# Attention and dequantised FFN on eight cores: finer row maxima, split weight write-back, FFN loads on another queue

## Chip, cores, metric

The kernel runs as one program on all 8 cores of one Trainium2 chip. Each core works on its own 2048 of the 16384 tokens and holds copies of all weights; the cores exchange nothing. The metric is device time in microseconds (us) of the slowest core. The profile comes from one execution, and shows one core.

## What is computed

The reference, cut to what matters (zero biases left out here):

```python
xn = layernorm(x)                                  # x: 16384 tokens x 4096
q = einsum('bse,edh->bsdh', xn, Wq)                # 32 heads of 128
k = repeat(einsum('bse,edh->bsdh', xn, Wk), 4)     # 8 heads, each used 4 times
v = repeat(einsum('bse,edh->bsdh', xn, Wv), 4)
scores = einsum('bsdh,bseh->bsde', q, k) / sqrt(128)   # per token: 128 x 128
out = einsum('bsde,bseh->bsdh', softmax(scores, -1), v)
W = dequantize(qweight) * scales + zeros           # 4-bit weights, 4096 x 4096
ffn = xn @ W.T + 2 * (xn @ lora_A.T) @ lora_B.T
x = x + out + ffn
```

The attention is not over tokens. Each token has its own 128 x 128 score matrix between the channels of its heads, so the four q heads that share a k head are added up first, and each score matmul contracts over only 8 rows.

## The kernel before

A core's tokens are worked in four chunks of 512 (index `c`), each in four tiles of 128 tokens (index `m`). A chunk goes through four stages, one after the other:

1. Layer norm: SP loads `xt` (128 x 4096 f32, 2 MB), ACT and DVE compute it, TensorE transposes into `xnT`.
2. QKV: 48 units of weights, 1 MB each in the ring `wring` of three units, are loaded by POOL's queue (L410). TensorE uses two units at a time (a half), for each of the four `m` 16 matmuls (L460). In chunk 0 the load casts from f32 to bf16, and the unit in the ring is also written back to DRAM (`wbq`, `wbk`, `wbv`) by ACT's queue (L427 to L432), one by one, each after a wait on `we`, which TensorE counts up when `m` 0 has used the unit. The later chunks read these bf16 copies. In chunk 0 a load waits both for its ring slot (`wc`) and for a count of writes (`wbk`, L399).
3. Attention: 16 batches of 32 tokens. In each, SP and ACT issue eight small row moves each into `qg_sh` and `k_sh` (L564); phase A is 16 steps (`pin`) of two matmuls into `pAB` (L596), while DVE takes the negated row maximum (L616) of two steps at a time; from step 4 on TensorE waits for the maximum two pairs back (L590). TensorE transposes the maxima, DVE copies them to `Mt_s`, SP moves them into row 8 of `qg_sh` (L650), and phase B computes the scores again with the maximum subtracted (L674), ACT takes exp (L718), TensorE multiplies with v (L691), and DVE divides (L728, L744).
4. FFN: eight blocks of 512 output columns (index `nb`). A block's 4-bit weights come as four loads of 1 MB into the two halves of `qtb` (L799). DVE unpacks in eight steps `r` into the single buffer `dqs` (L823 high bits, L826 low bits), ACT converts each into `wring` (L845), TensorE does two halves of 4 x 16 matmuls (L874). Then for each `m` DVE scales (L896), TensorE adds the low-rank part (L909), DVE adds the residual `xr` (L920), sums (L927) and adds the attention (L938) into `cmbU`, and SP stores it (L945).

The order on each engine is that of the code, written out by hand. On DVE the unpacking of block `nb`+1 stands behind the last L938 of block `nb`. Its first step waits for two loads, and its fifth (`r` = 4) for the other two:

```python
for r in range(8):
    h = r // 2
    e.wait_ge(sem["qtl"].h, qtl0 + 32 * (h // 2 + 1))
```

POOL's queue holds for each block, in this order: the scales `sring` (L783), `bzr` (L790), four `qtb` loads (L799), each of which waits until DVE has used the half that it overwrites (`dqx`), and four `xr` loads of 256 KB (L805), which wait for the last L938 of the block before (`cmb`). SP's queue holds in this stage only the stores.

Of the kernel before, what the change touches and what calls it, by code (L numbers as in the profile page):

```python
# [44 lines left out]
FNB = 8  # L45
# [21 lines left out]
def build_program():  # L67
# [20 lines left out]
    with ExitStack() as ctx:  # L88
# [187 lines left out]
        for c in range(min(NCH, KCHUNKS)):  # L276
# [108 lines left out]
            for ni, (kind, nb) in enumerate(nbeff if KPHASE >= 2 else []):  # L385
# [38 lines left out]
                blk.gpsimd(qkv_gp)  # L424

                if c == 0:
                    def qkv_wb(e, u0=u0, nunits=nunits):  # L427
                        for ug, dst, srcslots in wb_units[u0:u0 + nunits]:
                            e.wait_ge(sem["we"].h, ug + 1)
                            e.dma_start(out=dst, in_=srcslots).then_inc(sem["wbk"].h, 16)  # L430
                            sem["wbk"].v += 16
                    blk.scalar(qkv_wb)  # L432

                banks = [pf0[:, 0:512], pf1[:, 0:512], pAB[:, 0:512], pAB[:, 512:1024]]

# [117 lines left out]
            for b in (range(min(NBAT, KBATCH)) if KPHASE >= 3 else []):  # L553
# [21 lines left out]
                def att_A(e, c=c, b=b, rm_cb=rm_cb, exp_cb=exp_cb, evq_ce=evq_ce):  # L575
                    if KSTAGE < 1:
                        return
                    e.wait_ge(sem["shf"].h, sem["shf"].v)
                    if b == 0:
                        e.wait_ge(sem["evq"].h, evq_ce)  # L580
                        e.wait_ge(sem["evl"].h, sem["evl"].v)
                        e.wait_ge(sem["exp"].h, sem["exp"].v)
                    exp_prev = sem["exp"].v
                    rm_prev = sem["rm"].v
                    for pin in range(16):
                        pp = b * 16 + pin
                        sl = pp % 8
                        bcol = (sl % 4) * 512 + (sl // 4) * 256
                        if pin >= 4:
                            e.wait_ge(sem["rm"].h, rm_prev + (pin - 4) // 2 + 1)  # L590
                        elif b > 0 or c > 0:
                            e.wait_ge(sem["exp"].h, exp_prev + pin - 3)
                        last = None
                        for j in range(2):
                            slot = 2 * pin + j
                            last = e.matmul(pAB[:, bcol + j * 128:bcol + (j + 1) * 128],  # L596
                                            qg_sh[0:8, slot * 128:(slot + 1) * 128],
                                            k_sh[0:8, slot * 128:(slot + 1) * 128],
                                            start=True, stop=True,
                                            skip_group_check=(j == 1))  # L600
                        sem["A"].inc(last)
                blk.tensor(att_A)

                def att_rm(e, b=b):
                    if KSTAGE < 2:
                        return
                    if sem["mdma"].v >= 32:
                        e.wait_ge(sem["mdma"].h, sem["mdma"].v - 16)
                    for pj in range(8):
                        e.wait_ge(sem["A"].h, sem["A"].v - 16 + 2 * pj + 2)  # L610
                        sl = (b * 16 + 2 * pj) % 8
                        a0 = ((sl % 4) * 512 + (sl // 4) * 256) // 256
                        src = pAB.ap().rearrange("p (a j x) -> p a j x", j=2, x=128)[:, a0:a0 + 3:2, :, :]
                        dstm = Mb[:, (b % 2) * 32 + 4 * pj: (b % 2) * 32 + 4 * pj + 4].rearrange(
                            "p (a j) -> p a j", j=2)
                        i = e.reduce_max(dstm, src, axis=AX.X, negate=True)  # L616
                        sem["rm"].inc(i)
                blk.vector(att_rm)
# [35 lines left out]
                def att_BAV(e, b=b, exp_cb=exp_cb, c=c, e7_vchan=e7_vchan):  # L654
# [8 lines left out]
                    def emit_B(pin):  # L663
                        pp = b * 16 + pin
                        sl = pp % 8
                        bcol = (sl % 4) * 512 + (sl // 4) * 256
                        e.wait_ge(sem["rm"].h, sem["rm"].v - 8 + pin // 2 + 1)
                        need_ex = exp_start + pin - 3
                        if need_ex > 0:
                            e.wait_ge(sem["exp"].h, need_ex)  # L670
                        last = None
                        for j in range(2):
                            slot = 2 * pin + j
                            last = e.matmul(pAB[:, bcol + j * 128:bcol + (j + 1) * 128],  # L674
                                            k_sh[0:9, slot * 128:(slot + 1) * 128],
                                            qg_sh[0:9, slot * 128:(slot + 1) * 128],
                                            start=True, stop=True,
                                            skip_group_check=True)
                        sem["B"].inc(last)
# [96 lines left out]
            for nb in (range(FNB) if KPHASE >= 4 else []):  # L776
                u0 = wcons[0]

                def ffn_gp(e, c=c, nb=nb):
                    nbg = c * FNB + nb  # L780
                    if nbg >= 2:
                        e.wait_ge(sem["ev1"].h, 4 * (nbg - 1))
                    e.dma_start(out=sring[:, (nb % 2) * 512:(nb % 2 + 1) * 512],  # L783
                                in_=scin[0:1, nb * 512:(nb + 1) * 512].to_broadcast([128, 512])).then_inc(sem["sr"].h, 16)
                    sem["sr"].v += 16
                    if nbg == 0:
                        e.wait_ge(sem["bzr_"].h, bz_built)
                    if nbg >= 2:
                        e.wait_ge(sem["ffn2"].h, 4 * (nbg - 1))
                    e.dma_start(out=bzr[:, (nb % 2) * 512:(nb % 2 + 1) * 512],  # L790
                                in_=bz_dram[:, nb * 512:(nb + 1) * 512]).then_inc(sem["bzl"].h, 16)
                    sem["bzl"].v += 16
                    dqx0 = sem["dqx"].v
                    for h in range(4):
                        tgt = dqx0 + 2 * h - 2
                        if tgt > 0:
                            e.wait_ge(sem["dqx"].h, tgt)
                        src = qt[((nb * 4 + h) * 128):((nb * 4 + h + 1) * 128), :]
                        e.dma_start(out=qtb[:, (h % 2) * 2048:(h % 2 + 1) * 2048],  # L799
                                    in_=src).then_inc(sem["qtl"].h, 16)  # L800
                        sem["qtl"].v += 16
                    if nbg >= 1:
                        e.wait_ge(sem["cmb"].h, 4 * nbg)
                    for m in range(MT):
                        e.dma_start(out=xr[:, (m % 4) * 512:(m % 4 + 1) * 512],  # L805
                                    in_=xin[c * 512 + m * 128: c * 512 + (m + 1) * 128,
                                            nb * 512:(nb + 1) * 512]).then_inc(sem["xrl"].h, 16)
                        sem["xrl"].v += 16
                blk.gpsimd(ffn_gp)

                dqc0 = sem["dqc"].v
                dqx0 = sem["dqx"].v
# [201 lines left out]
```

## Time and profile before

| what | value |
|---|---|
| median of 2 runs | 6869.42 us (6814.18 to 6924.67) |
| the profiled execution's own time | 6800.74 us |
| its span on the core shown (slowest) | 6799.0 us |
| spans of the 8 cores | 6775.7 to 6799.0 us |
| TensorE busy (share of the span) | 3758.3 us (55%) |
| VectorE (DVE) busy | 1337.2 us (20%) |
| ScalarE (ACT) busy | 1229.5 us (18%) |
| GpSimd (POOL) busy | 272.6 us (4%) |

The span runs from the first to the last instruction of the core. Busy time counts only computing; an engine that waits or issues a DMA is not busy. A chunk takes about a quarter of the span.

### The profile page before, as it was taken

What the parts mean: (1) busy time and instruction counts of PE and PEld (TensorE: products, weight loads), DVE (VectorE), ACT (ScalarE), POOL (GpSimd) and SP (SyncE); (2) the same over time, 40 slices, a digit from 0 to 9 for tenths busy, and PEclk for the clock granted to TensorE, in tenths of its full rate; (3) what the DMA queues carried; (4) which work ended last, traced back from release to release, by engine and by line L of the source; (5) the groups of instructions that cost most, each with busy time, mean ns of one, the idle gap of its engine ahead of it and who ended that gap; (6) DMA issues with size and microseconds to landing.
All of it is one profiled execution on the core that took longest, in us unless ns stands there. A gap on an engine that the chain in (4) does not pass through costs nothing.

```text
span 6799.0 us, 52941 instructions; the slowest of 8 cores (6775.7 to 6799.0 us)
## 1 busy us (share of the span) xinstructions
PE 3758.3 (55%) x17600; PEld 1631.5 (24%) x17600; DVE 1337.2 (20%) x1747; ACT 1229.5 (18%) x1664; POOL 272.6 (4%) x518
## 2 busy tenths in 40 slices
PE   0666644555266664456526665445562667544655
PEld 0222222222122222222212222222221222222222
DVE  3000122233300012232330001223323000222233
ACT  3000022222300012222230001222223000122222
POOL 0000000000000000000000000000000000000000
PEclk9888755677578865567658886557775788655767
DMA  2566300232222210022222221003222222000232
GB/s 72 145 171 172 105 6 6 76 107 93 90 74 87 87 49 6 6 84 105 101 74 87 87 87 37 6 6 107 93 95 71 92 91 87 25 6 11 104 105 81
DMA packets 146709, 508.51 MB, mean 75 GB/s; under 512 B 68100, under 2 KB 68308, under 8 KB 97302
## 3 DMA queue, kind: packets, MB, share of 16 engines
q0 software_dynamic: 62128, 378.23, 18.0%
q1 hardware_dynamic: 52840, 72.35, 3.1%
q10 hardware_dynamic: 31488, 54.56, 2.1%
q8 instruction: 159, 2.61, 0.2%
q14 instruction: 94, 0.77, 0.0%
HBM read 458.34 MB, written 84.03 MB: 80 GB/s over the span
## 4 chain that ended last, share of the span: by engine, by line
PE 44%; DMA 17%; DVE 13%; ACT 12%; issue 9%; ACTq 4%; DVEq 1%; SPq 0%; POOLq 0%; POOL 0%
PE pf L460 13%; PE pAB L460 9%; PE pAB L874 6%; PE pf L874 6%; ACT wring L845 5%; DMA wring<-wbq 4%; ACTq L564 4%; DVE Mb L616 3%; PE pAB L674 3%; ACT Et L718 3%; PE pV L691 2%; DMA wring<-wq 2%; PE pAB L596 2%; DVE dqs L826 2%; DMA qg_sh<-Mt_s 2%
## 5 line engine op out<-in xcount | busy, mean ns | idle before, releaser
L460 PE MATMUL pf<-wring,xnT 128*128 128x512 bf16 x3072 | 876.6, 456 | 702.5 <-DMA wring<-wbq 324.8
L874 PE MATMUL pf<-wring,xnT 128*128 128x512 bf16 x2048 | 715.2, 512 | 507.5 <-ACT wring L845 507.5
L718 ACT ACT_TABLE_LOAD x64 | 82.1, 1283 | 3419.1 <-PE pAB L674 3419.1
L460 PE MATMUL pAB<-wring,xnT 128*128 128x512 bf16 x3072 | 678.7, 379 | 0.0
L460 PEld LDWEIGHTS pf<-wring,xnT 128*128 128x128 bf16 x3072 | 341.2, 113 | 1236.1 <-issue 1009.8
L845 ACT ACTIVATE wring<-dqs 128x2048 bf16<-128x2048 int32 x256 | 488.8, 1909 | 587.6 <-DVE dqs L823 271.8
L596 PE MATMUL pAB<-k_sh,qg_sh 8*128 8x128 bf16 x2048 | 284.8, 294 | 425.9 <-DMA k_sh<-k_rm 337.8
L674 PE MATMUL pAB<-qg_sh,k_sh 9*128 9x128 bf16 x2048 | 370.0, 285 | 190.7 <-DMA qg_sh<-Mt_s 171.2
L874 PEld LDWEIGHTS pf<-wring,xnT 128*128 128x128 bf16 x2048 | 229.5, 120 | 987.6 <-issue 900.9
L874 PE MATMUL pAB<-wring,xnT 128*128 128x512 bf16 x2048 | 452.5, 379 | 0.0
L718 ACT ACTIVATE Et<-pAB 128x256 bf16<-128x256 f32 x1024 | 384.8, 383 | 261.9 <-PE pV L691 206.0
L616 DVE TENSOR_REDUCE Mb<-pAB 128x4 bf16<-128x512 f32 x512 | 331.2, 687 | 363.9 <-PE pAB L596 362.9
L460 PEld LDWEIGHTS pAB<-wring,xnT 128*128 128x128 bf16 x3072 | 300.7, 98 | 362.4
L691 PE MATMUL pV<-v_chan,Et 128*128 128x9 bf16 x2048 | 216.3, 180 | 221.5 <-ACT Et L718 214.7
L366 PE MATMUL pT<-identb,xns 128*128 128x128 bf16 x512 | 64.7, 306 | 457.9 <-ACT xns L349 412.1
L493 DVE CAST qg_rm<-pf 128x512 bf16<-128x512 f32 x16 | 10.3, 686 | 1508.8 <-PE pf L471 1508.8
L596 PEld LDWEIGHTS pAB<-k_sh,qg_sh 8*128 8x128 bf16 x2048 | 176.3, 115 | 527.0 <-issue 524.5
L874 PEld LDWEIGHTS pAB<-wring,xnT 128*128 128x128 bf16 x2048 | 200.5, 98 | 241.5
L823 DVE TENSOR_SCALAR dqs<-qtb 128x2048 int32<-128x2048 int32 x128 | 156.9, 1226 | 467.4 <-ACT wring L845 253.2
L691 PEld LDWEIGHTS pV<-v_chan,Et 128*128 128x128 bf16 x2048 | 137.5, 106 | 434.6 <-issue 434.3
L826 DVE TENSOR_SCALAR dqs<-qtb 128x2048 int32<-128x2048 int32 x128 | 157.1, 1227 | 315.1 <-ACT wring L845 279.3
L799 POOL DMA_DIRECT2D qtb<-qt x128 | 68.5, 536 | 3652.4 <-DVE dqs L826 3626.0
(95 smaller groups left out, 1607.1 us busy)
## 6 DMA issues: line engine op xcount, KB each, us to landing
qtb<-qt POOLq DMA_DIRECT2D x128, 1024.0 KB, 5.2
wring<-wbq POOLq DMA_DIRECT2D x96, 1024.0 KB, 6.6
wring<-wq POOLq DMA_DIRECT2D x32, 1024.0 KB, 9.3
xt<-xin SPq DMA_DIRECT2D x16, 2048.0 KB, 7.8
wbq<-wring ACTq DMA_DIRECT2D x32, 1024.0 KB, 4.4
xr<-xin POOLq DMA_DIRECT2D x128, 256.0 KB, 6.2
out<-cmbU SPq DMA_DIRECT2D x128, 256.0 KB, 2.0
wring<-wbk POOLq DMA_DIRECT2D x24, 1024.0 KB, 6.5
```

The source lines that it names most:

```text
L460: ins = e.matmul(banks[m], xnT_ap(k, m), wring[:, slot * 512:(slot + 1) * 512], start=(jj == 0 and half == 0 and k == half * 16), stop=False)
L564: e.dma_start(out=dstv, in_=srcv).then_inc(sem["shf"].h, 16)
L596: last = e.matmul(pAB[:, bcol + j * 128:bcol + (j + 1) * 128], qg_sh[0:8, slot * 128:(slot + 1) * 128], k_sh[0:8, slot * 128:(slot + 1) * ...
L616: i = e.reduce_max(dstm, src, axis=AX.X, negate=True)
L674: last = e.matmul(pAB[:, bcol + j * 128:bcol + (j + 1) * 128], k_sh[0:9, slot * 128:(slot + 1) * 128], qg_sh[0:9, slot * 128:(slot + 1) * ...
L691: ins = e.matmul(pV[:, spos * 9:spos * 9 + 9], Et[:, eslot * 128:(eslot + 1) * 128], v_chan[:, tok:tok + 8 * 512 + 1:512], start=(spos == ...
L718: i2 = e.activation(dst, src, AF.Exp, scale=INVSQ)
L799: e.dma_start(out=qtb[:, (h % 2) * 2048:(h % 2 + 1) * 2048], in_=src).then_inc(sem["qtl"].h, 16)
L823: i = e.tensor_scalar(dqs[:], srcq, 4, None, ALU.logical_shift_right)
L826: i = e.tensor_scalar(dqs[:], srcq, 15, None, ALU.bitwise_and)
L845: i = e.activation(wring[:, s0 * 512:(s0 + 4) * 512], dqs[:], AF.Identity)
L874: ins = e.matmul(banks4[m], xnT_ap(k, m), wring[:, slot * 512:(slot + 1) * 512], start=(k == 0), stop=(k == 31))
```

## The change

It has three parts. First, in chunk 0 the write-backs of even units stay on ACT's queue, and those of odd units go to SP's. Second, the row maximum is taken per step instead of per two steps: 16 reduces of 128 x 256 per batch in place of 8 of 128 x 512, with the counts that TensorE waits for changed to match. Third, the `qtb` and `xr` loads of a block leave POOL's queue for SP's, where they stand ahead of the block's stores.

```diff
@@ -424,12 +424,15 @@
                 blk.gpsimd(qkv_gp)

                 if c == 0:
-                    def qkv_wb(e, u0=u0, nunits=nunits):
+                    def qkv_wb(e, par, u0=u0, nunits=nunits):
                         for ug, dst, srcslots in wb_units[u0:u0 + nunits]:
+                            if ug % 2 != par:
+                                continue
                             e.wait_ge(sem["we"].h, ug + 1)
                             e.dma_start(out=dst, in_=srcslots).then_inc(sem["wbk"].h, 16)
                             sem["wbk"].v += 16
-                    blk.scalar(qkv_wb)
+                    blk.scalar(lambda e: qkv_wb(e, 0))
+                    blk.sync(lambda e: qkv_wb(e, 1))

                 banks = [pf0[:, 0:512], pf1[:, 0:512], pAB[:, 0:512], pAB[:, 512:1024]]

@@ -587,7 +590,7 @@
                         sl = pp % 8
                         bcol = (sl % 4) * 512 + (sl // 4) * 256
                         if pin >= 4:
-                            e.wait_ge(sem["rm"].h, rm_prev + (pin - 4) // 2 + 1)
+                            e.wait_ge(sem["rm"].h, rm_prev + pin - 3)
                         elif b > 0 or c > 0:
                             e.wait_ge(sem["exp"].h, exp_prev + pin - 3)
                         last = None
@@ -606,13 +609,12 @@
                         return
                     if sem["mdma"].v >= 32:
                         e.wait_ge(sem["mdma"].h, sem["mdma"].v - 16)
-                    for pj in range(8):
-                        e.wait_ge(sem["A"].h, sem["A"].v - 16 + 2 * pj + 2)
-                        sl = (b * 16 + 2 * pj) % 8
-                        a0 = ((sl % 4) * 512 + (sl // 4) * 256) // 256
-                        src = pAB.ap().rearrange("p (a j x) -> p a j x", j=2, x=128)[:, a0:a0 + 3:2, :, :]
-                        dstm = Mb[:, (b % 2) * 32 + 4 * pj: (b % 2) * 32 + 4 * pj + 4].rearrange(
-                            "p (a j) -> p a j", j=2)
+                    for pin in range(16):
+                        e.wait_ge(sem["A"].h, sem["A"].v - 16 + pin + 1)
+                        sl = (b * 16 + pin) % 8
+                        bk = ((sl % 4) * 512 + (sl // 4) * 256) // 128
+                        src = pAB.ap().rearrange("p (k x) -> p k x", x=128)[:, bk:bk + 2, :]
+                        dstm = Mb[:, (b % 2) * 32 + 2 * pin: (b % 2) * 32 + 2 * pin + 2]
                         i = e.reduce_max(dstm, src, axis=AX.X, negate=True)
                         sem["rm"].inc(i)
                 blk.vector(att_rm)
@@ -664,7 +666,7 @@
                         pp = b * 16 + pin
                         sl = pp % 8
                         bcol = (sl % 4) * 512 + (sl // 4) * 256
-                        e.wait_ge(sem["rm"].h, sem["rm"].v - 8 + pin // 2 + 1)
+                        e.wait_ge(sem["rm"].h, sem["rm"].v - 16 + pin + 1)
                         need_ex = exp_start + pin - 3
                         if need_ex > 0:
                             e.wait_ge(sem["exp"].h, need_ex)
@@ -790,6 +792,9 @@
                     e.dma_start(out=bzr[:, (nb % 2) * 512:(nb % 2 + 1) * 512],
                                 in_=bz_dram[:, nb * 512:(nb + 1) * 512]).then_inc(sem["bzl"].h, 16)
                     sem["bzl"].v += 16
+                blk.gpsimd(ffn_gp)
+
+                def ffn_xr(e, c=c, nb=nb):
                     dqx0 = sem["dqx"].v
                     for h in range(4):
                         tgt = dqx0 + 2 * h - 2
@@ -799,6 +804,7 @@
                         e.dma_start(out=qtb[:, (h % 2) * 2048:(h % 2 + 1) * 2048],
                                     in_=src).then_inc(sem["qtl"].h, 16)
                         sem["qtl"].v += 16
+                    nbg = c * FNB + nb
                     if nbg >= 1:
                         e.wait_ge(sem["cmb"].h, 4 * nbg)
                     for m in range(MT):
@@ -806,7 +812,7 @@
                                     in_=xin[c * 512 + m * 128: c * 512 + (m + 1) * 128,
                                             nb * 512:(nb + 1) * 512]).then_inc(sem["xrl"].h, 16)
                         sem["xrl"].v += 16
-                blk.gpsimd(ffn_gp)
+                blk.sync(ffn_xr)

                 dqc0 = sem["dqc"].v
                 dqx0 = sem["dqx"].v
```

SP's queue before, from the last batch of chunk 0's attention into the FFN stage:

```order
99 L564 DMA qg_sh<-qg_rm 1x32x128 x7
100 L652 UNCONDITIONAL_BRANCH
101 L650 DMA qg_sh<-Mt_s 1x32x128 [waits s_e7,s_B]
102 L949 UNCONDITIONAL_BRANCH
103 L945 DMA out<-cmbU 128x512 [waits s_cmb]
104 L949 UNCONDITIONAL_BRANCH
105 L945 DMA out<-cmbU 128x512 [waits s_cmb]
106 L949 UNCONDITIONAL_BRANCH
107 L945 DMA out<-cmbU 128x512 [waits s_cmb]
```

Each store waits for its L938, and nothing stands between the stores. The same place now (line numbers of the changed kernel: L804 is the `qtb` load, L811 the `xr` load, L951 the store):

```order
113 L652 DMA qg_sh<-Mt_s 1x32x128 [waits s_e7,s_B]
114 L815 UNCONDITIONAL_BRANCH
115 L804 DMA qtb<-qt 128x2048 x2
116 L804 DMA qtb<-qt 128x2048 [waits s_dqx] x2
117 L811 DMA xr<-xin 128x512 x4
118 L955 UNCONDITIONAL_BRANCH
...
125 L951 DMA out<-cmbU 128x512 [waits s_cmb]
126 L815 UNCONDITIONAL_BRANCH
127 L804 DMA qtb<-qt 128x2048 [waits s_dqx] x4
128 L811 DMA xr<-xin 128x512 [waits s_cmb]
129 L811 DMA xr<-xin 128x512 x3
```

Block 0's loads stand behind the last small move of the attention; those of block 1 stand behind the fourth store of block 0, and so on. Where they stood, in POOL's queue before (blocks 0 and 1 of chunk 0):

```order
19 L410 DMA wring<-wv 128x4096 [waits s_wc,s_wbk] x4
20 L809 UNCONDITIONAL_BRANCH
21 L783 DMA sring<-scin 128x512
22 L790 DMA bzr<-bz_dram 17x512 [waits s_bzr_]
23 L799 DMA qtb<-qt 128x2048 x2
24 L799 DMA qtb<-qt 128x2048 [waits s_dqx] x2
25 L805 DMA xr<-xin 128x512 x4
26 L809 UNCONDITIONAL_BRANCH
27 L783 DMA sring<-scin 128x512
28 L790 DMA bzr<-bz_dram 17x512
29 L799 DMA qtb<-qt 128x2048 [waits s_dqx] x4
30 L805 DMA xr<-xin 128x512 [waits s_cmb]
```

There no store stood ahead of a load. POOL keeps the `sring` and `bzr` loads.

## Rows read from the trace of the kernel before

**Rows 1.** Windows of chunk 0: length, then busy of PE, PEld, DVE, ACT, POOL.

```profile
185.00:766.00 581.00, 382.23 (x1542) 159.56 (x1541) 14.03 (x24) 0.00 (x0) 25.84 (x49) 0.83 0.67 171
766.00:1232.00 466.00, 233.04 (x1660) 123.50 (x1658) 105.52 (x187) 116.66 (x272) 0.00 (x0) 0.52 0.03 7
1232.00:1759.00 527.00, 305.11 (x1064) 111.19 (x1064) 165.05 (x194) 132.46 (x72) 41.95 (x79) 0.71 0.29 101
```

**Rows 2.** Waits of the whole span: us in total, times, longest us.

```profile
PE pf L874 <- ACT wring L845: 507.5, 224, 7.7
...
DVE dqs L823 <- DMA qtb<-qt: 214.1, 33, 8.0
```

**Rows 3.** Timeline (start us, us) around the border of two FFN blocks in chunk 0.

```profile
1291.23 0.69 DVE L938 TENSOR_TENSOR cmbU<-cmbW,ogT 128x512 f32<-128x512 f32 x1 [0.24 <-DVE cmbW L927]
...
1292.00 65.65 SPq L945 DMA_DIRECT2D out<-cmbU  x5
...
1299.64 0.69 DVE L938 TENSOR_TENSOR cmbU<-cmbW,ogT 128x512 f32<-128x512 f32 x1 [0.24 <-DVE cmbW L927]
1300.25 1.22 DVE L823 TENSOR_SCALAR dqs<-qtb 128x2048 int32<-128x2048 int32 x1
...
1304.95 1.86 PE L874 MATMUL pf<-wring,xnT 128*128 128x512 bf16 x4 [7.28 <-ACT wring L845]
...
1319.61 1.23 DVE L823 TENSOR_SCALAR dqs<-qtb 128x2048 int32<-128x2048 int32 x1 [6.45 <-DMA qtb<-qt]
...
1324.78 0.56 POOL L799 DMA_DIRECT2D qtb<-qt  x1 [7.37 <-DVE dqs L826]
1328.32 1.91 ACT L845 ACTIVATE wring<-dqs 128x2048 bf16<-128x2048 int32 x1 [5.42 <-PE pAB L874]
...
1335.45 0.53 POOL L799 DMA_DIRECT2D qtb<-qt  x1 [10.11 <-DVE dqs L826]
```

**Rows 4.** The DMA view, issues: count, KB each, median us to landing.

```profile
qtb<-qt POOLq DMA_DIRECT2D x128, 1024.0 KB, 5.2
...
qg_sh<-qg_rm SPq DMA_DIRECT2D x512, 8.0 KB, 1.8
```

**Rows 5.** The tile xt: its loads on SP, a reduce of it (min/median/max ns), the landing.

```profile
L292 SPq DMA_DIRECT2D xt<-xin x16: 327/334/361, 57.6 to 5211.7; - x16
L309 DVE TENSOR_REDUCE ss<-xt x16: 4408/4420/4421, 65.3 to 5220.1; 128x1 f32<-128x4096 f32 x16
...
DMA to landing us min/median/max: 7.4/7.8/10.3
```

**Rows 6.** The page's group of the row maxima: busy us, mean ns.

```profile
L616 DVE TENSOR_REDUCE Mb<-pAB 128x4 bf16<-128x512 f32 x512 | 331.2, 687 | 363.9 <-PE pAB L596 362.9
```

**Rows 7.** Timeline of phase A of one batch in chunk 0.

```profile
817.06 1.00 PE L596 MATMUL pAB<-k_sh,qg_sh 8*128 8x128 bf16 x8 [5.98 <-DMA k_sh<-k_rm]
817.74 1.29 DVE L616 TENSOR_REDUCE Mb<-pAB 128x4 bf16<-128x512 f32 x2 [5.66 <-PE pAB L596]
...
818.58 1.18 PE L596 MATMUL pAB<-k_sh,qg_sh 8*128 8x128 bf16 x8 [0.52 <-DVE Mb L616]
...
819.27 1.29 DVE L616 TENSOR_REDUCE Mb<-pAB 128x4 bf16<-128x512 f32 x2 [0.24 <-PE pAB L596]
...
822.31 1.29 DVE L616 TENSOR_REDUCE Mb<-pAB 128x4 bf16<-128x512 f32 x2 [0.23 <-PE pAB L596]
```

**Rows 8.** Timeline of QKV in chunk 0: two loads, then the matmuls.

```profile
296.00 0.53 POOL L410 DMA_DIRECT2D wring<-wq  x1 [22.64 <-DMA wbq<-wring]
297.10 0.53 POOL L410 DMA_DIRECT2D wring<-wq  x1 [0.58 <-PE pAB L460]
...
309.80 8.76 PE L460 MATMUL pf<-wring,xnT 128*128 128x512 bf16 x32 [11.58 <-DMA wring<-wq]
```

**Rows 9.** Line L460 in chunk 0, then in chunk 2: first and last start.

```profile
L460 PE MATMUL pf<-wring,xnT x768: 379/379/634, 184.9 to 765.5; 128*128 128x512 bf16 x192
...
L460 PE MATMUL pf<-wring,xnT x768: 376/379/634, 3566.9 to 4119.7; 128*128 128x512 bf16 x192
```

## Prediction

> **What bounds the kernel now.** I read the windows by stage first, then the list of waits, then the timeline of each place that the change touches, since the three parts lie in three different stages. In chunk 0 QKV takes 581 us, attention 466 and FFN 527 [rows 1]; no engine is busy throughout any of them (TensorE 382, 233 and 305 us), so each stage is bound by chains of waits. The list says which: TensorE waits 507.5 us in all for the converted FFN weights, 224 times, which is 7 times in each of 32 blocks [rows 2].
>
> The timeline at an FFN border shows the chain that matters most. The last L938 of a block runs from 1299.64 for 0.69 us, the first unpacking of the next block starts at 1300.25, as that one drains, and TensorE gets its first converted weights at 1304.95, after 7.28 us idle [rows 3]. Nothing covers this stretch: DVE, ACT and TensorE work in turn. The unpacking can start at once because its data is already there. POOL issued the next block's first two qtb loads in the middle of the block before (1324.78 and 1335.45 in the block shown, some 40 and 30 us ahead of its end) [rows 3]. So the border is free of transfers, and it is passed 7 times in each of 4 chunks: 28 times.
>
> **The loads go behind the stores (third part).** SP's queue is in order. In the changed order the loads of block nb+1 stand behind the fourth store of block nb, and that store waits for the last L938. All four loads of a block are thus issued after its border, and the two that the first step needs are late for their full time. The distance at a border, step by step:
> - L938's end to the store's issue: L938 starts at 1291.23 and lasts 0.69, the store is issued at 1292.00, so 0.08 us [rows 3].
> - The store's own issue: 0.33 us, by the xt loads on the same queue [rows 5].
> - Two qtb loads are 2 MB. An xt load is 2 MB on SP's queue and lands 7.8 us after its issue (7.4 at least) [rows 5]. I take 7.8 for both loads together.
> - The store's 256 KB are moved ahead of them. 8 KB land in 1.8 us [rows 4], so the 2 MB of xt took 6.0 us beyond that, and an eighth of it is 0.75 us.
> - Before, the unpacking started 0.08 us ahead of L938's end.
>
> The sum is 0.08 + 0.33 + 7.8 + 0.75 + 0.08 = 9.0 us, and over 28 borders 252 us. From below, with 7.4 us and no share for the store, it is 7.9 us and 221 us. One 1 MB load from POOL lands in 5.2 us [rows 4]; if a load's latency overlapped wholly and the pair took only that and 1 us more, it would be 6.7 us and 188 us, the lower end that I keep. From above, two loads one after the other take 10.4 us with their issues on top, 11.2 us in all, 314 us.
>
> Block 0 of each chunk pays nothing: its first loads now stand behind the last small move of the attention, ahead of phase B of the last batch. Its cover is that phase. The third and fourth loads wait for DVE's steps as before. DVE does wait for them now (6.45 us at 1319.61), but this costs nothing: the next conversion on ACT stands idle until 1328.32 for a ring slot that TensorE frees (5.42 us <- PE pAB L874) [rows 3]. A landing that is a microsecond or two earlier or later moves nothing there. The xr loads follow on SP, long before L920 wants them. The stores are not late, for all loads ahead of them in the queue have been issued by then.
>
> **The row maxima (second part).** In phase A DVE now does 16 reduces per batch instead of 8; in 64 batches 1024 instead of 512. One of 512 elements takes 0.687 us [rows 6], and two in a row 1.29 us [rows 7], so the second starts 0.60 after the first. No row prices 256 elements; it is worked out from the reduce of 4096 elements in 4.42 us [rows 5]: (4.42 - 0.69) / 3584 is 1.04 ns per element, 0.27 us for 256. Before, the phase runs from 817.74, the first reduce, to 822.31 + 1.29 = 823.60: 5.86 us [rows 7]. It holds waits: the pairs repeat every 1.52 us though they are busy 1.29. After, a start follows a start by 0.60 - 0.27 = 0.33 us, and the last takes 0.69 - 0.27 = 0.42: 15 x 0.33 + 0.42 = 5.4 us. The first starts a fourth of 1.00 us earlier, since it waits for two matmuls of the 8 and not for four [rows 7]. DVE then sets the pace: the way round (reduce 0.42, 0.15 until TensorE starts, and 0.69 - 0.25 until the result is there [rows 7]) is 1.0 us for four steps, against 1.3 us of DVE's own. That is 0.7 us less per batch. I take 0.5, for 16 waits leave more room for gaps than 8: 32 us in 64 batches. From above (a loss): if nothing overlaps, 16 x 0.42 = 6.7 us, less 0.25, is 0.6 us more, 41 us. From below: if TensorE alone set the pace, 32 matmuls at 0.125 and one reduce from 817.06 end at 821.5 instead of 823.6 [rows 7], 2.1 us or 134 us less. I stay near the two back to back reduces, since they are this very operation.
>
> The Trainium skill speaks against this part: "VectorE: DVE Perf Modes", in the section on the TRN2 errata, says that many small tiles pay a fixed latency each, gives 120 cycles plus one per element from PSUM, and asks for at least 512 elements per instruction. By it 16 reduces take 6.3 us and 8 take 5.3, an estimate of 1.0 us or 64 us of loss in all. The two reduces in 1.29 us show a part of that latency overlapped; by the rule the time would be 7016 + 32 + 64 = 7112 us.
>
> **The write-backs (first part).** Of 48 writes in chunk 0, 24 move to SP's queue, where nothing else stands at that time. POOL stands 22.64 us ahead of a load until a write has landed [rows 8], which looks like much. But of the two loads of a half only the first is held by them (296.00). The second waits for TensorE (297.10), and TensorE starts at 309.80, when both have landed [rows 8]. Writes that end sooner move only the first load. All that chunk 0 pays over chunk 2, for writes and for reading f32, is the difference between first and last start of L460: 580.6 against 552.8 us [rows 9], 27.8 us. I take 5 us, and keep 28 as the gain; two queues that get in each other's way could lose as much.
>
> **The sum.** The profiled execution took 6800.7 us (span 6799.0). 6800.7 + 252 - 32 - 5 = 7016 us, 3.2% more. The median of the runs shown, 6869, stands between a run of 6814 and one of 6925; the profiled execution is near the former, and I forecast for runs like it.
>
> **The rivals.**
> *The transfers take longer.* Store and loads share one queue and the other seven cores load at the same moment. If the store takes its own 1.8 us or more ahead of the two, and they 10.4 us, the border costs about 12.8 us: 358 us, and 7122 us in all. For it: the POOL loads need 5.2 us for 1 MB. Against: the xt load moves twice as much in 7.8 us, also with all cores at once.
> *The maxima lose.* Without overlap the second part costs 41 us instead of gaining 32: 7089 us.
> *The borders or the maxima turn out better.* With 188 us for the borders and 80 for the maxima: 6904 us, within 2%. The point from which this decides is 5.9 us per border or less, if the maxima give what I take (136 us is 2%; 136 + 37 over 28 is 6.2). The shortest xt landing, 7.4 us, speaks against.
> *The new queue pays for itself: not slower.* DVE's 214.1 us of waits for qtb [rows 2] are the fifth step's, 6.45 us in each block. If they were on the path, and loads from SP's queue came so early that they vanished, 6800.7 + 252 - 37 - 214 = 6802 us. It decides from some 2.2 us per block on (71 us of 214 bring the rise under 2%). Against it stands the conversion behind, idle for TensorE until 1328.32 whatever DVE does [rows 3], and that a transfer of 1 MB cannot land at once. The Trainium skill has a rule for this side: "DMA: Bandwidth & Descriptors", in the section that compares SWDGE, HWDGE and iDMA, says that loads issued from SP are spared the interference of DVE that GpSimd's descriptor writing meets. No run so far shows these loads on SP.
> *The change doesn't do what it says:* the pair of loads would have to be issued ahead of the stores. The order of SP's queue excludes it.
>
> **How the numbers follow.** Chances: forecast 0.66, longer transfers 0.12, maxima that lose 0.08, better borders or maxima 0.10, queue that pays 0.04. Faster or slower by 2% is about what a measurement tells from no change. The first three are slower by over 2%, except for 0.02 of the forecast's low tail: 0.84. Same: 0.10, that tail's 0.02 and half of the fourth: 0.14. Faster: 0.02, the other half, where the maxima also gain their most. The range takes the forecast with 188 to 314 us at the borders and leaves the ends of the maxima and the rivals' cores out in part: 6935 to 7105.
>
> **What would show it.** In the profile after, each border shows DVE's first unpacking idle for qtb, 8 to 9 us, 28 times; the sum of DVE's waits for qtb rises from 214 us to some 450. The first two loads of a block are issued right behind the store. TensorE's idle time ahead of L874 at the border goes from 7.3 to some 16 us. FFN stages grow from 527 to some 590 us, attention stages shrink by some 8 us, QKV of chunk 0 stays within 10 us. The reduces' mean is 0.42 us, and they are 0.33 apart. I am wrong if the border's wait is under 6 us, if loads are issued before the stores, or if attention grows.

## The result and the profile after

The changed kernel takes 7045 us (median of 11 runs) where the kernel before takes 6814 (median of 10): a ratio of 1.035, 95% interval 1.0327 to 1.0374. The ratio leaves out the runs in which the cores of one die show a lower granted clock and take over 1% longer (three of the 11: 7162 to 7205 us). The forecast of 7016 us is 29 us low and inside its range.

The profiled execution took 7093 us; its slowest core, 4, is longer than core 0 mostly by two QKV stages (chunk 2: 609 us against 564, at a granted clock of 0.67 against 0.78; chunk 3: 579 against 564). So I read core 0 of both kernels, which is also the core of the rows ahead of the prediction: 6799.0 before, 7022.2 after.

Stage times are read from first starts: QKV begins with the first L460 (L463 after) of a chunk, attention with the first L564, FFN with the first L823, layer norm with the next xt load. Sums over the four chunks of core 0, in us:

| stage | before | after | difference |
|---|---|---|---|
| layer norm | 573.3 | 569.5 | -3.8 |
| QKV | 2288.2 | 2282.8 | -5.4 |
| attention | 1838.8 | 1794.3 | -44.5 |
| FFN | 2098.7 | 2375.6 | +276.9 |
| all | 6799.0 | 7022.2 | +223.2 |

The list of waits of core 0 after (us in total, times, longest us), which answers to [rows 2]:

```profile
PE pf L880 <- ACT wring L851: 784.4, 224, 18.8
...
DVE dqs L829 <- DMA qtb<-qt: 438.8, 60, 11.4
```

TensorE's wait for converted weights grew from 507.5 to 784.4 us, by 276.9: the whole growth of the FFN stages. DVE waits for qtb 60 times instead of 33. The first border of chunk 0 after, as a timeline of core 0 (start us, us), answers to [rows 3]:

```profile
1288.14 4.54 SPq L951 DMA_DIRECT2D out<-cmbU  x2
...
1291.59 0.69 DVE L944 TENSOR_TENSOR cmbU<-cmbW,ogT 128x512 f32<-128x512 f32 x1 [0.24 <-DVE cmbW L933]
1292.77 21.61 SPq L804 DMA_DIRECT2D qtb<-qt  x4
1301.37 1.23 DVE L829 TENSOR_SCALAR dqs<-qtb 128x2048 int32<-128x2048 int32 x1 [9.09 <-DMA qtb<-qt]
...
1306.08 1.87 PE L880 MATMUL pf<-wring,xnT 128*128 128x512 bf16 x4 [16.46 <-ACT wring L851]
...
1319.07 1.23 DVE L829 TENSOR_SCALAR dqs<-qtb 128x2048 int32<-128x2048 int32 x1 [5.09 <-DMA qtb<-qt]
...
1329.62 1.91 ACT L851 ACTIVATE wring<-dqs 128x2048 bf16<-128x2048 int32 x1 [7.26 <-PE pAB L880]
```

The last L944 ends at 1292.28, the loads are issued from 1292.77 on behind the store, and DVE stands 9.09 us for them. TensorE stands 16.46 us instead of 7.28. The fifth unpacking now waits 5.09 us, and the conversion behind it waits for TensorE all the same, and longer (7.26 us against 5.42).

I took the distances between all steps of all 32 blocks from the timeline of core 0 (means, us):

| from, to | before | after |
|---|---|---|
| end of the last L938 to the first unpacking (28 borders) | -0.08 | 9.66 |
| fourth to fifth unpacking | 7.69 | 6.49 |
| sixth to seventh unpacking | 7.18 | 8.52 |
| all other steps of a block together | 50.66 | 50.65 |

28 borders of 9.74 us more are 273 us. The fifth unpacking comes 1.20 us sooner, and the seventh gives 1.34 us back: 0.14 us in 32 blocks, 4 us. Together that is the 277 us of the stage.

Phase A of one batch, core 0 after, answers to [rows 7]:

```profile
846.02 5.05 PE L599 MATMUL pAB<-k_sh,qg_sh 8*128 8x128 bf16 x32 [6.19 <-DMA k_sh<-k_rm]
...
846.50 5.39 DVE L618 TENSOR_REDUCE Mb<-pAB 128x2 bf16<-128x256 f32 x16 [5.66 <-PE pAB L599]
```

The 16 reduces stand in one row without idle time between them, 5.39 us, and the last ends 5.87 us after TensorE's start. Before it was 823.60 - 817.06 = 6.54 [rows 7]. So a batch gains 0.67 us, 64 batches 43 us: the attention's -44.5. The page gives the mean of one reduce:

```profile
L618 DVE TENSOR_REDUCE Mb<-pAB 128x2 bf16<-128x256 f32 x1024 | 345.2, 412 | 303.9 <-PE pAB L599 303.9
```

### The profile page after: what moved, and what is told of

The parts are those of the page before. It is cut to its first block, busy times and chain, and to the rows that moved or that the text cites. A ratio compares the mean times of both kernels' runs of the same rounds, so it can differ in the third digit from the quotient of the medians.

```text
span 7091.5 us, 53749 instructions; the slowest of 8 cores (7020.8 to 7091.5 us)
## 1 busy us (share of the span) xinstructions
PE 3844.2 (54%) x17384; PEld 1620.3 (23%) x17600; DVE 1353.5 (19%) x2259; ACT 1229.9 (17%) x1664; POOL 137.0 (2%) x262
## 3 DMA queue, kind: packets, MB, share of 16 engines
q0 software_dynamic: 33456, 210.44, 10.2%
## 4 chain that ended last, share of the span: by engine, by line
PE 42%; DMA 19%; DVE 14%; ACT 12%; issue 8%; ACTq 4%; DVEq 0%; SPq 0%; POOLq 0%
PE pf L463 13%; PE pAB L463 9%; ACT wring L851 6%; PE pAB L880 6%; PE pf L880 6%; DMA wring<-wbq 4%; DVE Mb L618 4%; ACTq L567 4%; DMA qtb<-qt 3%; PE pAB L676 3%; ACT Et L720 3%; PE pV L693 2%; DMA wring<-wq 2%; DVE dqs L832 2%; DVE dqs L829 2%
## 5 line engine op out<-in xcount | busy, mean ns | idle before, releaser
L463 PE MATMUL pf<-wring,xnT 128*128 128x512 bf16 x3008 | 899.4, 468 | 695.1 <-DMA wring<-wbq 316.7
L463 PE MATMUL pAB<-wring,xnT 128*128 128x512 bf16 x3008 | 719.7, 397 | 4.1
L463 PEld LDWEIGHTS pf<-wring,xnT 128*128 128x128 bf16 x3072 | 347.6, 115 | 1244.9 <-issue 1089.1
L599 PE MATMUL pAB<-k_sh,qg_sh 8*128 8x128 bf16 x2048 | 317.9, 285 | 346.7 <-DMA k_sh<-k_rm 336.7
L880 PE MATMUL pAB<-wring,xnT 128*128 128x512 bf16 x2004 | 456.4, 383 | 2.5
L618 DVE TENSOR_REDUCE Mb<-pAB 128x2 bf16<-128x256 f32 x1024 | 345.2, 412 | 303.9 <-PE pAB L599 303.9
L463 PEld LDWEIGHTS pAB<-wring,xnT 128*128 128x128 bf16 x3072 | 311.0, 101 | 396.7 <-issue 146.7
L496 DVE CAST qg_rm<-pf 128x512 bf16<-128x512 f32 x16 | 10.3, 685 | 1553.2 <-PE pf L474 1553.2
L599 PEld LDWEIGHTS pAB<-k_sh,qg_sh 8*128 8x128 bf16 x2048 | 148.3, 105 | 509.2 <-issue 508.8
```

The lines of the kernel that those rows point to most:

```text
L463: ins = e.matmul(banks[m], xnT_ap(k, m), wring[:, slot * 512:(slot + 1) * 512], start=(jj == 0 and half == 0 and k == half * 16), stop=False)
L880: ins = e.matmul(banks4[m], xnT_ap(k, m), wring[:, slot * 512:(slot + 1) * 512], start=(k == 0), stop=(k == 31))
```

## The experiments

All are read by the same stages and distances, on core 0 of each run's profile. Where a ratio stands beside a time, the kernel was run several times, and the ratio is to the kernel before on the same chip; the others ran once. Between kernels that leave the border as it is in the changed kernel, the mean border over the eight cores is 9.4 to 9.6 us, and single cores have 9.1 to 10.3.

**One part at a time.** The third part alone on the kernel before (first and second part as before):

> The kernel before with the third part alone (qtb and xr loads on SP's queue behind the stores; write-backs and row maxima as before). Theory (the loads behind the stores cost the whole loss): FFN stages longer by about 277 us in all, as between before and after, the first unpacking of a block 9.7 us after the last L938 at 28 borders, attention stages unchanged; in all 270 to 280 us above before (ratio 1.040), that is slower than the full change by about 45 us. Rival (the parts disturb each other, for instance the odd write-backs and the loads share SP): the border costs less than 9 us here and the time stays at or under that of the full change.

Measured: 7075 us, ratio 1.0386 (1.0316 to 1.0456). FFN stages 2371.7 us, border 9.60, attention 1837.5. On core 0 it takes 44 us more than the full change (7066.5 against 7022.2). The cost needs nothing of the other parts, and the gain of the attention is missing.

The other two parts without the third:

```diff
-                blk.gpsimd(ffn_gp)
-
-                def ffn_xr(e, c=c, nb=nb):
...
-                blk.sync(ffn_xr)
+                blk.gpsimd(ffn_gp)
```

> The changed kernel with the third part undone (qtb and xr loads back on POOL's queue), so parts one and two alone. Theory: border back at -0.1 us, FFN stages as before within 5 us, attention stages 44 us shorter; about 45 to 50 us below before (ratio 0.993). Rival (the maxima's gain in the attention is paid back elsewhere): ratio 1.00.

Measured: 6765 us, ratio 0.9948 (0.9900 to 0.9996). Border -0.08, FFN 2094.4, attention 1794.9. The 44 us of the attention arrive.

The first part alone:

> The kernel before with the first part alone (odd write-backs on SP's queue). Theory (writes are not on the path of QKV in chunk 0, which waits for the later of two loads, and that one is released by TensorE): chunk 0's QKV stage within 3 us of before's 591 us, ratio 1.000. Rival (POOL's waits for writes are on the path and two queues shorten them): 10 to 28 us less in chunk 0's QKV stage, ratio 0.996 to 0.998.

Measured: ratio 1.0016 (0.9957 to 1.0075). Chunk 0's QKV stage differs by over 10 us between the cores of one run, so its mean over the 8 cores is the measure: 591.0 us with the split, 594.1 before. Over all runs of this study with full writes, the means with the split are 590.2, 591.0, 593.9, 594.4, 595.8, 596.0, 597.7, 597.8 and 601.5, and without it 589.7, 592.3 and 594.1. On one and the same chip they are 590.2 and 591.0 with it, 589.7 and 592.3 without. No gain from the split shows. That writes are not on the path does not follow from it; see below.

The second part alone:

> The kernel before with the second part alone (row maxima per step). Theory: phase A 0.67 us shorter in each of 64 batches, 43 us, all of it in the attention stages; ratio 0.9937. Rival (each small reduce pays its full latency): no gain or a loss of up to 64 us.

Measured: ratio 0.9961 (0.9917 to 1.0004), attention stages 1788.0 us against 1838.8; as a mean over the eight cores 1785.5 against 1830.4, so 45 us where 43 were expected. The interval of the time just holds 1; the stage doesn't: the gain is there, and the rival of a loss is out.

**The place in the queue, or the queue.** In the next kernel the loads stay on SP, and only the first two of the next block move ahead of this block's stores:

```diff
                         sem["xrl"].v += 16
+                    if nb + 1 < FNB:
+                        ffn_ql(e, c, nb + 1, (0, 1))
                 blk.sync(ffn_xr)
```

(`ffn_ql` issues the loads given, with the waits that they had.)

> The changed kernel, but on SP's queue the first two qtb loads of the next block stand ahead of this block's four stores (after its xr loads), and only the third and fourth behind them. Theory (the place in the queue costs it, not the queue): the border returns from 9.7 us to -0.1 us, FFN stages to about 2100 us in all, time 45 to 55 us below before (ratio 0.992). Rival (SP's queue itself is slower, or the loads take bandwidth from the stage): the border returns, but FFN stages stay over 10 us longer than before's. Second rival (the stores now come late behind loads that wait for DVE): L938 waits for its output buffer.

Measured: 6785 us, ratio 0.9949 (0.9926 to 0.9972), border -0.08:

```profile
1295.79 0.69 DVE L951 TENSOR_TENSOR cmbU<-cmbW,ogT 128x512 f32<-128x512 f32 x1 [0.24 <-DVE cmbW L940]
1296.40 1.22 DVE L836 TENSOR_SCALAR dqs<-qtb 128x2048 int32<-128x2048 int32 x1
...
1301.10 1.87 PE L887 MATMUL pf<-wring,xnT 128*128 128x512 bf16 x4 [7.28 <-ACT wring L858]
```

TensorE is back at its 7.28 us, on SP's queue. So the place behind the stores is the cause, and the queue is not. The ratio is a little above the 0.992 expected. FFN stages of core 0 take 2108.5 us, 10 to 14 more than with the loads on POOL (2098.7, 2094.4), which looks like the first rival's second half. It isn't: cores 4 to 7 take 2094 to 2097 us here, and 2095 to 2099 with the loads on POOL. The longer stages are all on cores 0 to 3. Core 0's is that of chunk 0, 534 us at a granted clock of 0.69, where core 2 of the same execution and core 0 of the kernel with the loads on POOL both have 523 us at 0.71. L938's counterpart doesn't wait for its buffer more than before (14.1 us in all, 15.5 before).

**What the border's 9.7 us are made of.** A semaphore for each half of qtb, so that the first unpackings need one load:

```diff
-                                    in_=src).then_inc(sem["qtl"].h, 16)
-                        sem["qtl"].v += 16
+                                    in_=src).then_inc(sem["qtm" if h % 2 else "qtl"].h, 16)
...
-                        e.wait_ge(sem["qtl"].h, qtl0 + 32 * (h // 2 + 1))
+                        e.wait_ge(sem["qtm" if h % 2 else "qtl"].h, qtl0 + 16 * (h // 2 + 1))
```

> The changed kernel, with a semaphore of its own for each half of qtb, so that the first two unpackings of a block wait for the first load alone. Theory (the border is the time to move the bytes of both loads): the first load lands about 3 us ahead of the second, the border falls from 9.7 to 6.2 to 6.8 us, 80 to 95 us less than the changed kernel. Rival (the border is a fixed time from issue to completion): the border stays over 8.5 us and the time within 30 us of the changed kernel.

Measured: 6969 us, ratio 1.0208 (1.0163 to 1.0253), border 6.91, so 2.75 us are the second megabyte, and the rival of a fixed time is out. The border is a tenth of a microsecond over what I gave. FFN stages are 73 us shorter than in the changed kernel, less than the 80 to 95 expected. The run shows a second thing: the fifth unpacking no longer waits for the fourth load either, and comes after 3.34 us instead of 6.49. The seventh then comes after 11.66 instead of 8.52: 3.15 us won and 3.14 lost again. The fifth step has slack, as the prediction said.

The two loads ahead of the fourth store, still behind the last L938:

```diff
                         e.wait_ge(sem["cmb"].h, sem["cmb"].v)
+                        if m == MT - 1 and nb + 1 < FNB:
+                            ffn_ql(e, c, nb + 1, (0, 1))
```

> The changed kernel, with the first two qtb loads of the next block ahead of the fourth store, but still waiting for the last L938. Theory (the store's issue of 0.33 us and its share of the transfer of 0.75 us are part of the border): border 8.5 to 8.8 us instead of 9.7. Rival (the store moves in the other direction and only its issue counts): 9.3 to 9.4 us.

Measured: border 8.44, FFN 2347.8 us. The store ahead costs 1.22 us of core 0's 9.66, in issue and transfer together; as means over the cores it is 8.54 against 9.63, so 1.09, and I had 1.08. The rival of the issue alone (9.3 to 9.4) is out. What is left is the pair of loads: 8.4 us from L938's end, against 7.8 + 0.08 in the sum.

**Why finer maxima gain.** TensorE again waits for pairs of reduces:

```diff
-                            e.wait_ge(sem["rm"].h, rm_prev + pin - 3)
+                            e.wait_ge(sem["rm"].h, rm_prev + 2 * ((pin - 4) // 2 + 1))
```

> The changed kernel with 16 reduces of 256 per batch, but TensorE waits in phase A for pairs of them, as before the change. Theory (the gain comes from the finer waits, which keep DVE busy back to back; the reduces alone give nothing): the 16 reduces take about 6.3 us from the first start to the last end instead of 5.4, and the attention stages return to about 1840 us from 1794. Rival (smaller reduces are faster by themselves, by overlapping): attention stays at 1794 to 1800 us.

Measured: the reduces take 5.55 us, attention 1801.8 us. My expectation was wrong: 37 of the 44.5 us of gain stay. I had forgotten DVE's side, which still starts after each single step. So the next kernel makes DVE wait for pairs too:

```diff
-                        e.wait_ge(sem["A"].h, sem["A"].v - 16 + pin + 1)
+                        e.wait_ge(sem["A"].h, sem["A"].v - 16 + 2 * (pin // 2) + 2)
```

> As the kernel with coarse TensorE waits, but DVE too waits for pairs of steps: 16 reduces of 256 handed over in both directions by pairs, as the 8 before. Theory, after the run with coarse TensorE waits kept the gain: what gives it is that DVE can start on the first step of a pair while TensorE works on the second; without that the four step cycle is 0.75 + 0.15 + 0.69 = 1.6 us, the 16 reduces take 6.2 to 6.4 us and attention stages return to 1830 to 1850 us. Rival (small reduces are faster by themselves): 5.5 to 5.6 us, attention 1795 to 1805 us.

Measured: attention 1860.2 us, 10 over the range expected, and the timeline of phase A is that of [rows 7] again, with four reduces where there were two:

```profile
843.43 1.42 DVE L618 TENSOR_REDUCE Mb<-pAB 128x2 bf16<-128x256 f32 x4 [5.66 <-PE pAB L599]
844.33 1.24 PE L599 MATMUL pAB<-k_sh,qg_sh 8*128 8x128 bf16 x8 [0.58 <-DVE Mb L618]
845.02 1.42 DVE L618 TENSOR_REDUCE Mb<-pAB 128x2 bf16<-128x256 f32 x4 [0.17 <-PE pAB L599]
...
848.19 1.42 DVE L618 TENSOR_REDUCE Mb<-pAB 128x2 bf16<-128x256 f32 x4 [0.17 <-PE pAB L599]
```

The four step cycle is 1.59 us (843.43 to 845.02), as worked out, and the reduces take 848.19 + 1.42 - 843.43 = 6.18 us against 5.86 with 8 large ones. So smaller reduces alone cost: 0.32 us per batch, 21 us in all. The handing over by single steps is what gains, 66 us (1860.2 to 1794.3): 58 when DVE may start after each step (1860.2 to 1801.8), and the last 8 when TensorE's waits are single too.

**What the write-backs cost.** First without them:

```diff
-                            if prev < 48:
-                                e.wait_ge(sem["wbk"].h, 16 * min(prev + 2 + (prev % 2), 48))
...
-                            lookahead = min(max(3, 2 * tblk + 2), 48)
+                            lookahead = min(2 * tblk + 3, 48)
...
-                        src = wsrc[0][rows, cols] if c == 0 else wsrc[1][rows, cols]
+                        src = wsrc[0][rows, cols]
...
-                    blk.scalar(lambda e: qkv_wb(e, 0))
-                    blk.sync(lambda e: qkv_wb(e, 1))
```

> The changed kernel without write-backs: no write to the bf16 copies, no wait for one, and all four chunks load the f32 weights with the cast (the output stays complete). It tells what the writes cost chunk 0. Theory (writes hold only the earlier of two loads of a half): chunk 0's QKV stage 580 to 592 us against 590 to 597 with writes, so that f32 reading costs the most of what chunk 0 has over the 563 us of the others; chunks 1 to 3 rise to the same 580 to 592 us. Rival (writes are on the path): chunk 0's QKV falls to 570 us or less.

Measured: chunk 0's QKV stage 647.2 us (mean of the cores), and 645 to 647 in the other chunks. It says nothing about the writes, since here TensorE also counts one load more. Hence a second kernel, with all counts as they are:

```diff
-                        src = wsrc[0][rows, cols] if c == 0 else wsrc[1][rows, cols]
+                        src = wsrc[0][rows, cols]
...
-                            e.dma_start(out=dst, in_=srcslots).then_inc(sem["wbk"].h, 16)
+                            e.dma_start(out=dst[:, 0:512], in_=srcslots[:, 0:512]).then_inc(sem["wbk"].h, 16)
```

> The run without write-backs had also to change the count of loads that TensorE waits for (one more than it needs), and its chunk 0 took 647 us: it tells nothing about the writes. Here all counts stay those of the changed kernel; each write-back moves an eighth of its bytes (the first 512 of 4096 columns), and chunks 1 to 3 load the f32 weights, so that the output stays complete. Theory (the writes hold only the earlier of two loads of a half): chunk 0's QKV stage, mean of the cores, 583 to 592 us against 590 to 598 in the runs with full writes, all of it by the earlier load's earlier start. Rival (the writes are on the path, by their landing or by their bandwidth): 575 us or less.

Measured: chunk 0's QKV stage 558.0 us (mean of the cores), 40 us less than the changed kernel's 597.7, and 32 less than the two kernels with the split that ran on the same chip (590.2, 591.0). The rival is right: the writes are on the path. One half of the QKV stage in the changed kernel, the same one as in [rows 8], and then in this:

```profile
297.42 0.53 POOL L410 DMA_DIRECT2D wring<-wq  x1 [22.19 <-DMA wbq<-wring]
298.84 0.53 POOL L410 DMA_DIRECT2D wring<-wq  x1 [0.89 <-PE pAB L463]
...
311.55 8.78 PE L463 MATMUL pf<-wring,xnT 128*128 128x512 bf16 x32 [11.58 <-DMA wring<-wq]
```

```profile
302.55 0.53 POOL L410 DMA_DIRECT2D wring<-wq  x1 [15.31 <-DMA wbq<-wring]
...
309.49 0.53 POOL L410 DMA_DIRECT2D wring<-wq  x1 [6.42 <-PE pAB L463]
...
317.05 9.99 PE L463 MATMUL pf<-wring,xnT 128*128 128x512 bf16 x32 [6.44 <-DMA wring<-wq]
```

With full writes the first load starts 1.4 us ahead of the second, and TensorE starts 12.7 us after the second's issue. With small ones the first has 6.9 us to itself, and TensorE starts 7.6 us after the second's issue. The second load is released by TensorE in both.

The half of [rows 8] is an extreme one. Over the last 22 halves of the stage on core 0, the first load of the changed kernel leads by 3.9 us and TensorE starts 10.2 us after the second's issue; with small writes it is 6.9 and 8.2 us. Whether it is the lead that counts or the bytes written, the changed kernel's own halves tell, where every write is full: of 84 halves (the third to the sixteenth, on the six cores whose matmul records are complete) the 24 with a lead under 3.5 us have TensorE start 11.2 us after the second's issue, and the 23 with a lead of 5 us or more 8.2 us, as with small writes. (The 23 are all on cores 6 and 7; but a line through the halves of each single core falls by 0.9 to 1.1 us per microsecond of lead as well.) So the second load takes longer when the first is still under way, and a long lead does as much with full writes as with small ones. The write's landing sets when the first starts, and that is how it comes to be on the path.

**Taking work out of the border.** The first four unpackings of the next block move on DVE behind this block's L896 steps, on top of the kernel with parts one and two:

```diff
-                blk.vector(ffn_dqx)
+                bi = c * FNB + nb
+                blk.vector(lambda e: ffn_dqx(e, bi, range(4 if nb else 0, 8)))
...
                     blk.vector(ffn_ev1m)
+                    if nb + 1 < FNB:
+                        blk.vector(lambda e, m=m: ffn_dqx(e, bi + 1, (m,)))
```

> Parts one and two, the loads on POOL as before, and the first four unpackings of the next block moved on DVE into the tail of this one, each behind an L896 step (m = 0 to 3), where DVE waits for TensorE. Theory (the stretch from the last L938 to TensorE's first matmuls is covered by nothing, so what is taken out of it is gained in full, as what was put in was lost in full): TensorE starts a block's first half some 10 to 15 us earlier relative to the last L938, FFN stages 280 to 420 us shorter in all, time 6350 to 6490 us, ratio 0.93 to 0.955. Rival (TensorE's second limit, ACT's pace of 3.4 us per conversion and the ring slots, takes most of it back later in the block, as the fifth step's wait was taken back): less than 100 us gained, ratio 0.98 or more.

Measured: 6399 us, ratio 0.9348 (0.9287 to 0.9408); FFN stages 1712.4 us against 2098.7. The timeline at a border of chunk 0:

```profile
1351.48 8.91 PE L878 MATMUL pf<-wring,xnT 128*128 128x512 bf16 x32
...
1353.52 0.69 DVE L944 TENSOR_TENSOR cmbU<-cmbW,ogT 128x512 f32<-128x512 f32 x1 [0.24 <-DVE cmbW L933]
```

TensorE starts the next block 2.7 us before the last addition of this one ends; before it was 4.6 us behind it [rows 3], and then went at the pace of ACT's conversions for three more, as the kernel before shows behind its row of 1304.95:

```profile
1308.64 1.86 PE L874 MATMUL pf<-wring,xnT 128*128 128x512 bf16 x4 [1.83 <-ACT wring L845]
...
1311.97 1.87 PE L874 MATMUL pf<-wring,xnT 128*128 128x512 bf16 x4 [1.47 <-ACT wring L845]
...
1315.31 6.87 PE L874 MATMUL pf<-wring,xnT 128*128 128x512 bf16 x20 [1.47 <-ACT wring L845]
```

This version beats both kernels. Against the kernel with parts one and two alone, FFN stages are 382 us shorter (2094.4 to 1712.4), 5.6% of the span before; the rest of the 6.5% is mostly the second part's.

## Why the prediction was right, and where not

- **The loads behind the stores.** Right in mechanism, place and count. The term was 9.0 us times 28, 252 us; it measured 9.74 us, 273 us. The store's share held (1.1 us as a mean over the cores). What was too small is the pair of loads: the first step starts 8.4 us after L938's end without a store ahead, where I took the single 2 MB load's 7.8 and 0.08. The sum from above, 11.2 us, leaves out the store's terms; the measurement doesn't reach it.
- **Block 0 of a chunk is covered, the fifth step has slack.** Right. The fifth step came 1.20 us sooner on SP and the seventh 1.34 us later; the kernel with a semaphore per half repeats it with 3.15 and 3.14. The rival in which the new queue pays for itself falls with it, and its second condition too: DVE's waits at the fifth step shrank by a microsecond and did not vanish. The median landing of a qtb load is 5.4 us from SP and 5.2 from POOL (core 0). Two points of decision in the prediction don't follow from its own sums: 136 + 37 over 28 is the 6.2 us that it gives, not 5.9 us per border, and a rise of 215 us comes under 136 with 79 us less, 2.5 us per block, not 71 and 2.2. Neither touches the forecast.
- **The row maxima.** The working gave 0.7 us per batch and I took 0.5, 32 us; it measured 0.67 and 44.5 us of stage. The caution was wrong: 16 waits left no gaps. The 0.33 us from start to start and the 0.42 for one held (5.39 us in a row, mean 412 ns). The Trainium skill's rule in "VectorE: DVE Perf Modes", section on the TRN2 errata, that small tiles each pay a fixed latency, holds in part: with the handing over unchanged, 16 small reduces cost 0.32 us per batch more than 8 large, a third of the 1.0 us estimated from its cycle counts. The waits that the smaller step removes are worth more than that, 66 us in all.
- **The write-backs.** The number (5 us) did no harm, as the split changes nothing that can be measured. The step that failed is "Writes that end sooner move only the first load", and with it the cap of 27.8 us. With writes of an eighth of the bytes the stage is 32 to 40 us shorter, since the first load starts earlier and the second then lands sooner. The working read this from one half, and an extreme one: a lead of 1.1 us, where the mean over the last 22 halves on core 0 is 3.9. The cap compared chunk 0 with a chunk that waits for one load more than it needs (the f32 weights take 644 us with that count). The split gains nothing because it does not bring the landings forward: the 48 writes land in 4.1 us (median, core 0) from ACT alone, and in 3.9 from ACT and 4.6 from SP when split; POOL's waits for the q writes are 310 us before and 307 after.
- **The sum.** On core 0: forecast +215, measured +223; the too small border (21 us) was in part made good by the too small gain of the maxima (12). That the two came so close is partly luck: the forecast's 5 us for the write-backs answer to nothing in chunk 0 (591.0 us before and after), while QKV stages of the other chunks and layer norms, which the change leaves alone, happen to be 9 us shorter.

Left open: why single stages ran at a lower granted clock (two QKV stages of core 4 in the changed kernel's profiled execution, FFN stages of cores 0 to 3 in that of the kernel that prefetches on SP), and why the pair of loads takes longer than the single load of 2 MB.

## What to carry to other kernels

When a DMA moves to another queue, list what stands ahead of it there and what that waits for: here a queue that was free took away a prefetch, and each of 28 uncovered borders paid the full landing of two loads. The same stretch then shows where the gain lies: taking the first unpackings out of it gave 5.6%. And a step may be made smaller for the sake of its waits even if the smaller instructions cost more by themselves; here most of it came from letting the engine that consumes (DVE) start after each small step. Last, read a wait from many rounds of a loop before building on it: one half of the QKV stage showed the two loads 1.1 us apart, and the mean was 3.9.

## What the runs showed of the hardware

With two loads of 1 MB issued one behind the other on SP, the step that waits for both started 8.4 us after the end of the instruction that released them, and 9.7 us with a 256 KB store ahead; a step that waits for the first alone started after 6.9 us behind the same store. A reduce of 256 f32 elements from PSUM took 412 ns and followed the one before it after 0.33 us. With two loads of 1 MB of bf16 (from f32 weights), the second was slower the closer it stood behind the first: TensorE started 11.2 us after its issue when the first led by less than 3.5 us, and 8.2 us when it led by 5 or more (changed kernel, chunk 0). What I had not expected is the price of one load too many in a count. In the kernel with small writes, all chunks load f32 weights; QKV takes 558 us in chunk 0, where TensorE waits for its own two loads, and 644 us in the others, where it waits for the next half's first load too. The kernel without writes shows that wait: at one half the next first load is issued at 320.44, and TensorE starts at 331.05. Chunk 0's loads also wait for the small writes, which the others' don't; I did not part the two, but such a wait can only hold a load back.
